# Graph layer and expert layer on one core: beta added by accumulating transfers, later reloads of the counts, one-hots by quads, normalising on ScalarE

**Profiler page.** How to read it: one execution, slowest core, us unless ns; L and a number is a source line. 1 busy time by engine, 2 the same in 40 slices (tenths; PEclk the granted TensorE clock), 3 DMA queues, 4 the chain that set the end, 5 groups by cost and what they waited for, 6 DMA issues and landing times.

```text
span 192.2 us, 3410 instructions
## 1 busy us (share of the span) xinstructions
PE 173.0 (90%) x1184; PEld 122.2 (64%) x1184; DVE 153.8 (80%) x428; ACT 82.6 (43%) x168; POOL 46.9 (24%) x91
## 2 busy tenths in 40 slices
PE   5899669999999999999289999999999999988960
PEld 3566346677777777776075666778676776765930
DVE  4789999999999989989006764897689589988882
ACT  3763243347443543442001324383287158378610
POOL 5664932404404402000001223111130321250000
PEclk9999978999999999999855999999999999999998
DMA  5945970365354553584300000000010110103033
GB/s 171 343 156 214 365 226 7 56 131 120 96 103 92 117 119 52 117 141 91 80 5 0 0 5 0 0 0 3 0 53 0 57 53 2 55 3 107 3 107 107
DMA packets 21564, 16.13 MB, mean 84 GB/s; under 512 B 15383, under 2 KB 16145, under 8 KB 21546
## 3 DMA queue, kind: packets, MB, share of 16 engines
q1 hardware_dynamic: 21342, 15.66, 30.6%
q0 software_dynamic: 96, 0.23, 0.4%
q10 hardware_dynamic: 108, 0.01, 0.0%
HBM read 10.02 MB, written 5.86 MB: 83 GB/s over the span
## 4 chain that ended last, share of the span: by engine, by line
PE 50%; DVE 18%; DMA 12%; POOL 7%; issue 5%; ACT 5%; SPq 1%; DVEq 1%; POOLq 0%; ACTq 0%
DMA counts<-count_stage 11%; PE p_A L540 5%; PE p_A L600 4%; PE p_S L700 4%; PE p_S L701 4%; PE p_G L576 3%; PE p_G L577 3%; PE p_G L580 3%; PE p_G L700 3%; PE p_G L701 2%; PE p_S L576 2%; PE p_S L580 2%; PE p_S L577 2%; POOL rstd L377 2%; DVE wn_raw L825 2%
## 5 line engine op out<-in xcount | busy, mean ns | idle before, releaser
L914 DVE TENSOR_TENSOR hot_row<-places,key_col 128x480 f16<-128x480 f16 x55 | 25.0, 454 | 1.1 <-PE p_A L600 1.1
L376 POOL TENSOR_SCALAR ve<-squares 125x1 f32<-125x1 f32 x20 | 5.0, 248 | 80.9 <-ACT wn_hi L470 61.9
L914 DVE TENSOR_TENSOR hot_col<-places,key_col 128x504 f16<-128x504 f16 x55 | 23.6, 429 | 0.0
L700 PE MATMUL p_G<-g_hi,adj 125*125 125x512 f16 x50 | 19.3, 386 | 4.4 <-DMA adj<-counts 4.4
L366 POOL TENSOR_TENSOR x_all<-x_all,bet 125x512 f32<-125x512 f32 x10 | 12.9, 1303 | 31.5 <-DVE h_all L822 31.5
L470 ACT ACTIVATE wn_hi<-wn_raw,neg_mean 125x512 f32<-125x512 f32 x10 | 7.2, 720 | 30.6 <-DVE neg_mean L822 30.6
L700 PE MATMUL p_S<-g_hi,adj 125*125 125x512 f16 x50 | 20.3, 405 | 0.0
L701 PE MATMUL p_S<-g_lo,adj 125*125 125x512 f16 x50 | 20.2, 403 | 0.0
L701 PE MATMUL p_G<-g_lo,adj 125*125 125x512 f16 x50 | 19.2, 384 | 0.0
L600 PEld LDWEIGHTS p_A<-hot_col,hot_row 128*120 128x120 f16 x220 | 15.1, 133 | 5.5 <-DVE hot_col L914 3.1
L600 PE MATMUL p_A<-hot_col,hot_row 128*120 128x125 f16 x220 | 15.8, 219 | 2.2 <-DVE hot_col L914 2.2
(11 more groups left out here) (176 smaller groups left out, 422.5 us busy)
## 6 DMA issues: line engine op xcount, KB each, us to landing
counts<-count_stage SPq DMA_DIRECT2D x27, 117.2 KB, 4.7
adj<-counts SPq DMA_DIRECT2D x10, 312.5 KB, 3.3
x_all<-in_x SPq DMA_DIRECT2D x10, 256.0 KB, 7.0
result<-s_all SPq DMA_DIRECT2D x10, 224.0 KB
wn_raw<-in_w_neigh_t SPq DMA_DIRECT2D x4, 256.0 KB, 4.2
ws_raw<-in_w_self_t SPq DMA_DIRECT2D x4, 256.0 KB, 5.2
w_raw<-in_w_t SPq DMA_DIRECT2D x2, 512.0 KB, 8.4
result<-s_all SPq DMA_DIRECT2D x10, 26.0 KB
```

The costliest lines, as they stand in the source:

```text
L700: pe.matmul(p_N[i % 2][0:ROWS, :], adj[:, b, src_tile], g_hi[:, b, :], start=(b == 0), stop=False)
L914: ins = dve.tensor_tensor(hot[:, q, :, :].rearrange("p c (r t) -> p c r t", t=2), places[:, 0:n].rearrange("p (r t) -> p r t", t=2).unsque ...
```

**Old kernel.**

- time, median of 3 runs: 195.7 us (193.92 to 195.85)
- profiled execution: its own time: 194.23 us
- profiled execution: span: 192.2 us
- TensorE busy: 173.0 us (90%)
- VectorE busy: 153.8 us (80%)
- ScalarE busy: 82.6 us (43%)
- GpSimd busy: 46.9 us (24%)
- longest line of the chain of waits: DMA counts<-count_stage, 11% of the span

**Task.**

```python
def _layernorm(x, eps=1e-05):
    m, v = jnp.mean(x, -1, keepdims=True), jnp.var(x, -1, keepdims=True)
    return (x - m) / jnp.sqrt(v + eps)

def gnn(h):                                   # 1250 nodes x 512, 20000 edges
    msg = h[dst] @ W_neigh.T + b_neigh
    neigh = segment_sum(msg, src) / maximum(degree(src), 1)
    x = h + relu(h @ W_self.T + b_self + neigh)
    return layernorm(x) * ln_gamma + ln_beta

x = x + gnn(_layernorm(x))
x = x + ffn(_layernorm(x))                    # router over 64 experts, top 2, capacity 512,
                                              # one shared w1, gelu, w2
```

**Change tried.** Beta is added to each tile of x_all by a transfer of GpSimd's queue with an add, behind h, in place of an addition on GpSimd. VectorE makes the one-hots of a quad in one pair of instructions, with three slots of quads in place of six of duos. From the third tile on ScalarE makes h, with the shift -mean/std from GpSimd, behind the copy of p_S; VectorE made it before. Statistics of a tile stand behind the one-hots that are made before them. There are six staging slots for four, and a tile is reloaded two quads behind the write that completes it.

```diff
-HOT_SLOTS = 6
-STAGE_SLOTS = 4
+QUAD_CHUNKS = 4 * (256 // 128)
+HOT_SLOTS = 3
+STAGE_SLOTS = 6
+RELOAD_LAG = 2
@@ sync queue
-                while tile < TILES and (4 * m >= PER_TILE * (tile + 1) or m == QUADS - 1):
+                while tile < TILES and (4 * (m - RELOAD_LAG) >= PER_TILE * (tile + 1) or m == QUADS - 1):
@@ GpSimd, inv_std
                 pool.tensor_tensor(r[:, t % 2, :], v_e[:, t % 2, :], minus_half[:, 0:1], ALU.pow).then_inc(rstd_sem, 1)
+                if t >= 2:
+                    pool.wait_ge(rstd_sem, t + 1)
+                    pool.tensor_scalar(shift[:, t % 2, :], mean_var[:, t % 2, 0:1], r[:, t % 2, :], -1.0,
+                                       ALU.mult, ALU.mult).then_inc(shift_done, 1)
@@ GpSimd
-            def add_beta(t):
+            for t in range(TILES):
+                if t + 3 < TILES:
+                    inv_std(var_done, rstd_done, mv, ve, rstd, t + 3)
                 pool.wait_ge(h_done, t + 1)
-                pool.tensor_tensor(x_all[:, t, :], x_all[:, t, :], bet[:, :], ALU.add).then_inc(xb_done, 1)
-
-            add_beta(0)
-            for t in range(1, TILES):
-                add_beta(t)
-                if 2 <= t < TILES - 1:
-                    inv_std(var_done, rstd_done, mv, ve, rstd, t + 1)
+                pool.dma_start(x_all_rows[:, t, :], bet_rows[:, :], accum_op=ALU.add).then_inc(xb_done, 16)
@@ ScalarE
+            def norm_x(t):
+                act.wait_ge(x_in[t], 16)
+                act.wait_ge(shift_done, t - 1)
+                act.activation(h_all[:, t, :], x_all[:, t, :], ACT.Identity, bias=shift[:, t % 2, :],
+                               scale=rstd[:, t % 2, :]).then_inc(h_done, 1)
...
                 act.activation(s_all[:, t, :], p_S[0:ROWS, :], ACT.Copy, scale=1.0 / (SH * SW)).then_inc(s_done, 1)
+                if t + 2 < TILES:
+                    norm_x(t + 2)
                 for _ in range(AFTER[t]):
                     stage_counts(m)
@@ TensorE, count
+                pe.wait_ge(hot_done, m + 1)
                 for g in quad_groups(m):
-                    duo = g // 2
-                    pe.wait_ge(hot_done, duo + 1)
@@ VectorE, edge_keys
-                norm_x(2)
@@ VectorE, one_hots
-            def one_hots(duo):
-                q = duo % HOT_SLOTS
-                if duo >= HOT_SLOTS:
-                    dve.wait_ge(counts_made, (duo - HOT_SLOTS) // 2 + 1)
-                keys = key_col[:, :, 2 * duo:2 * duo + 2, :, :].rearrange("p k g c t -> p k (g c) t")
+            def one_hots(m):
+                q, groups = m % HOT_SLOTS, quad_groups(m)
+                chunks = WCHUNKS * len(groups)
+                if m >= HOT_SLOTS:
+                    dve.wait_ge(counts_made, m - HOT_SLOTS + 1)
+                keys = key_col[:, :, groups.start:groups.stop, :, :].rearrange("p k g c t -> p k (g c) t")
@@ VectorE, order
-            for duo in range(4):
-                one_hots(duo)
+            for m in range(2):
+                one_hots(m)
             stats_x(3)
-            duo = 4
+            m = 2
             for t in range(1, TILES):
                 message_low(t)
                 if t <= 2:
                     turned_low_h(t + 1)
-                if t + 2 < TILES:
-                    norm_x(t + 2)
                 if 2 < t < TILES - 1:
                     turned_low_h(t + 1)
-                if t + 3 < TILES:
-                    stats_x(t + 3)
                 if t == 1:
                     count_valid()
                 if t + 1 < TILES:
-                    for n in range(min(2 * BEFORE[t + 1], DUOS - duo)):
-                        one_hots(duo)
-                        duo += 1
+                    for _ in range(BEFORE[t + 1]):
+                        one_hots(m)
+                        m += 1
+                if t + 3 < TILES:
+                    stats_x(t + 3)
...
-            dve.wait_ge(xb_done, TILES)
+            dve.wait_ge(xb_done, 16 * TILES)
```

More of the change, by code:

```diff
@@ L23 @@
 GROUPS = TILES * PER_TILE
-DUOS = GROUPS // 2
 QUADS = -(-GROUPS // 4)
 QUAD_COLS = 4 * PART
-HOT_SLOTS = 6
-STAGE_SLOTS = 4
+QUAD_CHUNKS = 4 * (256 // 128)
+HOT_SLOTS = 3
+STAGE_SLOTS = 6
+RELOAD_LAG = 2
 BEFORE = [0, 0, 1, 2, 1, 2, 1, 2, 2, 1]
@@ L125, in gnn_ffn @@
         key_col = sb("key_col", [128, 2, GROUPS, WCHUNKS, 2], f16)
[L126 to L130, removed]
+        hot_row_flat = sb("hot_row", [128, HOT_SLOTS * QUAD_CHUNKS * HOT_ROWS], f16)
+        hot_col_flat = sb("hot_col", [128, HOT_SLOTS * QUAD_CHUNKS * HOT_COLS], f16)
+        hot_row = hot_row_flat[:, :].rearrange("p (q c r) -> p q c r", q=HOT_SLOTS, c=QUAD_CHUNKS)
+        hot_col = hot_col_flat[:, :].rearrange("p (q c r) -> p q c r", q=HOT_SLOTS, c=QUAD_CHUNKS)
         count_stage = sb("count_stage", [HOT_ROWS, STAGE_SLOTS, QUAD_COLS], f16)
@@ L135, in gnn_ffn @@
         rstd = sb("rstd", [ROWS, 2, 1])
+        shift = sb("shift", [ROWS, 2, 1])
         ve = sb("ve", [ROWS, 2, 1])
@@ L231, in gnn_ffn @@
         dve_step, pool_step = sem("dve_step"), sem("pool_step")
-        var_done, rstd_done, h_done, xb_done = sem("var_done"), sem("rstd_done"), sem("h_done"), sem("xb_done")
+        var_done, rstd_done, shift_done, h_done, xb_done = sem("var_done"), sem("rstd_done"), sem("shift_done"), sem("h_done"), sem("xb_done")
         hT_made, hT_hi_done, hT_lo_done = sem("hT_made"), sem("hT_hi_done"), sem("hT_lo_done")
@@ L594, in count @@
                     pe.wait_ge(counts_staged, m - 1)
+                pe.wait_ge(hot_done, m + 1)
                 for g in quad_groups(m):
-                    duo = g // 2
-                    pe.wait_ge(hot_done, duo + 1)
                     for c in range(WCHUNKS):
-                        at = WCHUNKS * (g % 2) + c
+                        at = WCHUNKS * (g % 4) + c
                         ins = pe.matmul(p_A[m % 2][0:HOT_ROWS, PART * (g % 4):PART * (g % 4 + 1)],
-                                        hot_row[:, duo % HOT_SLOTS, at, :], hot_col[:, duo % HOT_SLOTS, at, 0:PART],
+                                        hot_row[:, m % HOT_SLOTS, at, :], hot_col[:, m % HOT_SLOTS, at, 0:PART],
                                         start=(c == 0), stop=(c == WCHUNKS - 1))
@@ L905, in count_valid @@
                                          op1=ALU.mult, accum_out=n_valid[:, :]).then_inc(n_valid_done, 1)
-            def one_hots(duo):
-                q = duo % HOT_SLOTS
-                if duo >= HOT_SLOTS:
-                    dve.wait_ge(counts_made, (duo - HOT_SLOTS) // 2 + 1)
-                keys = key_col[:, :, 2 * duo:2 * duo + 2, :, :].rearrange("p k g c t -> p k (g c) t")
+            def one_hots(m):
[4 more added lines that the diff above has]
+                keys = key_col[:, :, groups.start:groups.stop, :, :].rearrange("p k g c t -> p k (g c) t")
                 for hot, n, kind in ((hot_row, HOT_ROWS, 0), (hot_col, HOT_COLS, 1)):
-                    shape = [128, 2 * WCHUNKS, n // 2, 2]
-                    ins = dve.tensor_tensor(hot[:, q, :, :].rearrange("p c (r t) -> p c r t", t=2),
+                    shape = [128, chunks, n // 2, 2]
+                    ins = dve.tensor_tensor(hot[:, q, 0:chunks, :].rearrange("p c (r t) -> p c r t", t=2),
                                             places[:, 0:n].rearrange("p (r t) -> p r t", t=2).unsqueeze(1).broadcast_to(shape),
@@ L966, in _ @@
                 if t + 1 < TILES:
-                    for _ in range(2 * AFTER[t + 1]):
-                        one_hots(duo)
-                        duo += 1
+                    for _ in range(AFTER[t + 1]):
+                        one_hots(m)
+                        m += 1
                 if t >= TILES - 2:
@@ L972, in _ @@
                         sum_counts(b)
-            assert duo == DUOS
+            assert m == QUADS
             split_lo(w1_raw[:], w1_hi[:], w1_lo[:], 2 * KC)
```

**Effect.** New time over old: 0.959, so faster.

The changed kernel takes 187.03 us (185.81 to 188.47) beside 195.34 us for the kernel before in the same comparison: a ratio of 0.959, with a 95% interval of 0.950 to 0.968. A second comparison of the same two kernels gave 0.953 (0.945 to 0.961). A ratio compares, of each kernel, only the runs within about 1.5% of its fastest, so it can differ from that of the two medians. The profiled execution took 186.92 us, with a span of 185.1 us for 192.2 us.

A forecast was written before the change was run, and what follows sets the result against it. VectorE was taken to set the pace up to 27 us, then TensorE back to back to 88 us, then the end of the counts. Savings of 3.4 and 2.2 us, 5.6 off 195.7, gave 190.1 us, range 186.0 to 193.8.

The forecast's parts named there:

- transfers take the additions away, so about 3.3 us fall off the time: Before 27 us: without GpSimd's beta additions beside them, three early one-hots on VectorE shed about 3 x 1.1 = 3.3 us.
- the front: Stretch up to 27 us, paced by VectorE: shorter one-hots and some wait and normalising ahead save 3.4 us.
- the clock only for the stretch from 90 to 110 us: Around 90 to 110 us: shorter stalls may keep the granted clock (0.75 and 0.74) up; left out of the sum.
- What was held back from the front for GpSimd's iota running into the first one-hots: First one-hots: GpSimd's iota still overlaps them, so only 3.4 us was counted for the front.
- The term at the end: End of the counts: with six slots and late reloads the last write leaves right after its staging, saving 2.2 us.
- The way to a slower kernel: Transfers delay count writes and hold GpSimd, ScalarE's normalising stalls TensorE in some tiles: about 199 us; slower given 0.09.
- the long stretch: From about 27 to 88 us: TensorE runs back to back, so VectorE's savings there buy little by themselves.

**Why the size was missed and one step failed.**

**The main cause.** The forecast was 190.1 us, in a range of 186.0 to 193.8 us; 187.03 us were measured, inside the range, with 8.3 us gained for 5.6 us. The gain of 4 to 5 per cent has two main parts: TensorE starts the third tile 3.26 us earlier and at full clock, and the sync queue, with six slots and reloads two quads late, lets the last counts leave as soon as they are staged, for 2.2 us later before. The second part alone, on the kernel before, brings 0.983 of the time (0.975 to 0.991), and both together bring 0.953 and 0.959. Without the second part (the change with the old reloads and slots) the ratio is 0.997 (0.990 to 1.004), or 0.986 by the medians of all runs, though the tile starts just as early. By these times the two give more together than one by one, how much more isn't settled; at the last reload they add up: in the traces it reached TensorE 4.1 us earlier with the first part, 3.1 us with the second, and 6.6 and 7.5 us with both. The transfers with an add are not a cause: the changed kernel with beta added on GpSimd took 0.962 and, with the first three additions at their old place, 0.969.

**What also differs: TensorE's clock behind the last reload.** From there to the end of the span were 95.4 us before, 94.8 and 93.2 us in two traces of the changed kernel, and 91.7 and 91.8 us in the two with beta added on GpSimd. In these last two the granted clock was 1.00 from 90 to 110 us, where the kernel before had 0.75 and 0.74. The length of the wait ahead of it doesn't decide this by itself: with the late reloads alone TensorE waited only 0.28 us for the last reload, and the clock between 90 and 100 us was still 0.84. What does stays open.

**The step that failed: transfers take the additions away, so about 3.3 us fall off the time.** The collision was real and its size right: with the transfers alone in the kernel before, the stretch from the first one-hot to the third tile's start fell by 3.08 us (7.22 to 4.14). But that kernel took 1.010 of the time before (0.999 to 1.022). In its trace the sums over neighbours began 2.47 us earlier, and the last reload reached TensorE only 1.27 us earlier: the chain of count writes and reloads set the end, and it had grown slower (a write 5.5 us for 4.7 us in the median, 13.2 us of waiting for staging slots for 0.7 us). A saving at the front was added to a saving at the end as if all of it always reached the end. Nor are the transfers needed to take the early additions away: the new order on GpSimd, with the fourth tile's inverse deviation first, does it by itself, and additions on GpSimd at the new places left the third tile's start at 24.29 us. So that the front's 3.26 us came near the 3.4 us forecast is in part luck: the reason given for them was not the one that was needed.

The Trainium skill, SBUF — State Buffer, section "SBUF: two separate sides", says that a GpSimd instruction that reads SBUF and a VectorE instruction with two inputs in SBUF exclude each other for a whole instruction instead of sharing. The traces agree in kind: a quad's one-hot of 0.68 us took up to 1.75 us beside four additions that took 6.21 us together, 1.55 us each, where one away from one-hots took 1.27 us.

**The term that was mis-sized: the front, 3.4 us forecast.** It was 4.83 us at the beginning of the sums over neighbours: 3.26 us of earlier start, and about 1.6 us because the third tile's first eight products took 3.30 us before and 1.72 us after. Before, TensorE had idled for VectorE ahead of this tile and the granted clock was 0.83 between 20 and 30 us; after, TensorE had no such wait and the clock was 1.00. The prediction named the clock only for the stretch from 90 to 110 us and left it out of the sum. With these 1.6 us, 5.6 us would have been about 7.2 us, close to the 7.1 us of span, but in part because two smaller misses cancel: 0.5 us less at the end of the counts, 0.5 us more behind the last reload. The medians differ by 8.3 us. What was held back from the front for GpSimd's iota running into the first one-hots was not needed: the first one-hot, beside it, took 0.66 us, as later ones did.

**The term at the end, 2.2 us forecast, gave 1.7 us in the trace.** The mechanism held: the last write left 0.01 us behind its staging, and before it had stood 2.2 us. What ate the rest was the write itself, 5.76 us for 4.53 us; against that, the staging no longer waited 0.65 us for a slot. In the changed kernel with additions on GpSimd that write took 3.60 us and 3.63 us, so the transfers' load may be the reason. It is not shown: with the transfers but the old reloads and slots the write took 3.85 us, and without the transfers, with the old reloads and slots, 4.29 us, one write in each trace.

**The way to a slower kernel, collisions of the transfers with the count writes, happened in part.** Writes and slots show them in the kernel with the transfers alone. In the whole change six slots and the late reloads took up the delay: ScalarE's waits for a staging slot are gone there. ScalarE's normalising behind GpSimd's shift cost one early wait, 0.64 us ahead of the third tile's turning at 19.49 us, and did not stall TensorE in the long stretch: it was busy 10 us of every 10 us from 20 to 80 us.

**What stays open.** Quads, the normalising moved to ScalarE and the later statistics were never run one by one, so the front isn't shared out among them. That they suffice for the front without the transfers follows from the two runs with additions on GpSimd. What the late reloads are worth there doesn't: without transfers and without late reloads the changed kernel ran in 183.24, 184.34, 188.31 and 189.40 us, two of them as short as the whole change (184.35 us in the same comparison) and two not.

**What to carry to other kernels.**

Before two savings are added, follow each to the end: a saving ahead of a queue that stands and waits may be paid out only in part, and runs of each part without the other show it (here 0.997 without the late reloads, 0.983 with them alone, 0.953 and 0.959 together). An in-order queue that mixes writes with reads that wait for earlier writes should issue the reads late enough that their writes have landed, with buffers to match; two quads and two slots more brought 1.7% by themselves. Before moving work off an engine because it collides, test what the collision costs in time: here the kernel took 184.20 us with the first additions beside the one-hots and 184.18 us with them behind.

**What the runs showed of the hardware that was not expected.**

Transfers with an add need not be free for others. Ten of 256 KB, issued by GpSimd in about 0.93 us each and landing after 5.1 to 6.7 us in the medians of four traces, raised the median count write from 4.7 us to 5.5 us when they were the only change. With the late reloads in the changed kernel that write took 4.4 and 4.8 us with transfers and 3.5 and 3.7 us without; with the old reloads and slots there, it took 4.2 us either way. An addition on GpSimd took 1.27 us where no one-hot ran beside it, and held one-hots and one other instruction of VectorE (1.28 us for 0.39 us). Two that read PSUM (g_lo and hT) took 0.68 and 0.67 us beside one, no longer than elsewhere.
